# Position rows split once into two rounded parts and picked by a 0/1 matrix with 57 rows per tile, x loaded first

## The edit

The position and bias rows of all 19 tiles (18 patch tiles and the class tile) are laid into 57 partitions, copied by ScalarE to a rounded part `pos_hi`, and VectorE forms the remainder `pos_lo`. The 0/1 matrix now has 57 rows for each of 19 tiles (554 KB, before 3 KB) and is copied by ScalarE to the rounded type. The position of a tile is two F32R products behind the six products with the patch weights, before it was one float32 product ahead of them. The class tile's product moves behind the first pair of tiles, the first patches are loaded right behind the weights, and the rounds of the embedding are written out for TensorE instead of looped.

```diff
--- before.py
+++ after.py
@@ -28,6 +28,7 @@
 TILES = (S + 1) // 2
 PATCH_TILES = NPATCH // 2
 XSLOT = 6
+NPOS = 3 * (PATCH_TILES + 1)
 SP1 = S + 1
 
 HC = H // DC
@@ -87,7 +88,8 @@
         psum = ctx.enter_context(nc.psum_tensor("psum", [P, 8, 512], F32))
 
 
-        w_in_sem = sem("patch_weights_in")
+        w_in_sem, pos_in = sem("patch_weights_in"), sem("positions_in")
+        pos_hi_ready, pos_ready = sem("pos_hi_ready"), sem("pos_ready")
         c_in = sem("constants_in")
         wq_in = sem("attention_weights_in")
         first_base_in, base_in = sem("first_base_in"), sem("base_in")
@@ -130,8 +132,11 @@
         early = ExitStack()
         xs = early.enter_context(nc.sbuf_tensor("xs", [P, XSLOT, KP, P], F32))
         wp = early.enter_context(nc.sbuf_tensor("wp", [P, KP, D], F32))
-        posb_s = early.enter_context(nc.sbuf_tensor("posb_s", [3, PATCH_TILES + 1, D], F32))
-        sel_s = early.enter_context(nc.sbuf_tensor("sel_s", [3, 2, P], F32))
+        pos_raw = early.enter_context(nc.sbuf_tensor("pos_raw", [NPOS, D], F32))
+        pos_hi = early.enter_context(nc.sbuf_tensor("pos_hi", [NPOS, D], F32R))
+        pos_lo = early.enter_context(nc.sbuf_tensor("pos_lo", [NPOS, D], F32R))
+        sel_raw = early.enter_context(nc.sbuf_tensor("sel_raw", [NPOS, PATCH_TILES + 1, P], F32))
+        sel_s = early.enter_context(nc.sbuf_tensor("sel_s", [NPOS, PATCH_TILES + 1, P], F32R))
         raw_qkv = early.enter_context(nc.sbuf_tensor("raw_qkv", [P, DC, 3 * D], F32))
         raw_o = early.enter_context(nc.sbuf_tensor("raw_o", [P, DC, D], F32))
         raw_g = early.enter_context(nc.sbuf_tensor("raw_g", [P, DC, E], F32))
@@ -291,9 +296,9 @@
                              ).then_inc(x_in[n], 16)
 
             sp.dma_start(wp[:], w_patch).then_inc(w_in_sem, 16)
-            sp.dma_start(posb_s[:], posb).then_inc(w_in_sem, 16)
-            sp.dma_start(sel_s[:], sel).then_inc(w_in_sem, 16)
             load_x(0)
+            sp.dma_start(pos_raw[:], posb.rearrange("k t d -> (k t) d")).then_inc(pos_in, 16)
+            sp.dma_start(sel_raw[:], sel).then_inc(pos_in, 16)
             sp.dma_start(hid[:, PATCH_TILES:PATCH_TILES + 2, :], base[0:2 * P].rearrange("(i p) d -> p i d", p=P)
                          ).then_inc(first_base_in, 16)
             sp.dma_start(ident[:], ident_d).then_inc(c_in, 16)
@@ -357,10 +362,11 @@
                 return mm(dst, l_hi, r_lo, start=False, stop=stop)
 
 
-            def position(tile):
-                if isinstance(tile, int):
-                    return posb_s[:, tile, :]
-                return posb_s[:, bass.ds(tile, 1), :].rearrange("p o d -> p (o d)")
+            def position(dst, tile, start):
+
+                rows = sel_s[:, tile, :]
+                mm(dst, rows, pos_hi[:], start=start, stop=False)
+                return mm(dst, rows, pos_lo[:], start=False, stop=True)
 
             def embed(n, slot, loads):
 
@@ -368,9 +374,11 @@
                 after(pe, emb_read, n - (PB - 1))
                 for j in range(2):
                     dst = embed_bank(slot)[:, j, :]
-                    mm(dst, sel_s[:, 0, :], position(n * 2 + j), start=True, stop=False)
                     for c in range(KP):
-                        last = mm(dst, xs[:, 2 * slot + j, c, :], wp[:, c, :], start=False, stop=c == KP - 1)
+                        mm(dst, xs[:, 2 * slot + j, c, :], wp[:, c, :], start=c == 0, stop=False)
+                    if isinstance(n, int) and n == 0:
+                        pe.wait_ge(pos_ready, 2)
+                    last = position(dst, n * 2 + j, False)
                 last.then_inc(emb_ready, 1)
 
             def turn(n, others=(P, P)):
@@ -384,17 +392,15 @@
                                                    normed[0:r, j, c * P:(c + 1) * P], ident[0:r, 0:r])
                 last.then_inc(normed_used, 1)
 
-            pe.wait_ge(w_in_sem, 48)
-
-            mm(psum[:, CLASS_BANK, 0:D], sel_s[:, 1, :], position(PATCH_TILES), start=True, stop=True
-               ).then_inc(class_ready, 1)
+            pe.wait_ge(w_in_sem, 16)
             for n in range(PB):
                 embed(n, n, 1)
                 if n == 0:
+                    position(psum[:, CLASS_BANK, 0:D], PATCH_TILES, True).then_inc(class_ready, 1)
                     pe.wait_ge(c_in, 80)
                 else:
                     turn(n - 1)
-            with pe.Fori(1, ROUNDS) as r:
+            for r in range(1, ROUNDS):
                 for n in range(PB):
                     embed(r * PB + n, n, r + 1)
                     turn(r * PB + (n - 1))
@@ -640,6 +646,9 @@
                        [(feat_tb[:, :, bass.ds(n * 4 + 4 * PATCH_PAIRS, 4), :],
                          turned_bank(1).rearrange("p c j (t b) -> p c (j t) b", b=B))])
 
+            act.wait_ge(pos_in, 32)
+            copy(pos_hi[:], pos_raw[:]).then_inc(pos_hi_ready, 1)
+            copy(sel_s[:], sel_raw[:]).then_inc(pos_ready, 1)
             for n in range(PB):
                 if n:
                     embedded(n - 1, n - 1)
@@ -977,6 +986,8 @@
 
                 normalised(n * 3, n, tiles, lambda: after(dve, normed_used, n), normed_ready)
 
+            dve.wait_ge(pos_hi_ready, 1)
+            tt(out=pos_lo[:], in0=pos_raw[:], in1=pos_hi[:], op=ALU.subtract).then_inc(pos_ready, 1)
             dve.wait_ge(class_ready, 1)
             dve.wait_ge(first_base_in, 16)
             dve.wait_ge(c_in, 80)
@@ -1204,10 +1215,12 @@
     for n, part in enumerate(parts(slopes[:, None] * k.astype(np.float32)[None, :])):
         left[S + 3 + n] = 1
         right[S + 3 + n] = part
-    sel = np.zeros((3, 2, P), np.float32)
-    sel[0, :, :B] = 1
-    sel[1, :, B:] = 1
-    sel[2, 0, :] = 1
+    sel = np.zeros((3, PATCH_TILES + 1, PATCH_TILES + 1, P), np.float32)
+    for tile in range(PATCH_TILES + 1):
+        sel[0, tile, tile, :B] = 1
+        sel[1, tile, tile, B:] = 1
+        sel[2, tile, tile, :] = tile < PATCH_TILES
+    sel = sel.reshape(NPOS, PATCH_TILES + 1, P)
     mask = (np.arange(P)[:, None] // HD % QUAD == np.arange(QUAD)[None, :]).astype(np.float32)
     iota = np.broadcast_to(np.arange(E, dtype=np.float32), (P, E)).copy()
     return {"sel": sel, "ident": np.eye(P, dtype=np.float32), "bias_l": left, "bias_r": right.reshape(NBIAS, -1),
```

## The program it belongs to

```python
patch_emb = jnp.einsum('bnd,de->bne', patches, W) + b      # (64, 36, 768) x (768, 256)
cls = jnp.broadcast_to(class_token, (B, 1, EMBED))
emb = jnp.concatenate([cls, patch_emb], axis=1) + pos_emb  # this is where the change acts
...
h = jnp.concatenate([emb, txt], axis=1)
h = h + attn(_layernorm(h), W_Q, W_K, W_V, W_O)
h = h + ffn(_layernorm(h), w_gate, w_in, w_out)
```

## Baseline

| what | value |
|---|---|
| time, median of 3 executions | 825.55 us (825.14 to 827.14) |
| the profiled execution: its time, its span | 824.3 us, 822.5 us |
| TensorE matmul (PE) busy | 759.3 us, 92% of the span |
| VectorE (DVE), ScalarE (ACT), GpSimd (POOL) busy | 608.4, 464.3, 398.7 us |
| DMA rate in the first three slices of 20.6 us | 293, 249, 115 GB/s |
| DMA of one slot of patches (768 KB), x9, from issue to landing | 8.0 us (median) |
| granted TensorE clock by slice of 20.6 us | 1.0 in the first four slices, 0.6 in the fifth |

### Its profile

The page is one execution under the profiler, slowest core; times in us unless marked ns, Lnnn a source line. Parts: engine busy times, 40 slices in busy tenths (PEclk is TensorE's granted clock), DMA queues, the critical chain, the costliest instruction groups (busy, mean ns, idle before and its releaser), DMA issues.

```text
span 822.5 us, 21967 instructions
## 1 busy us (share of the span) xinstructions
PE 759.3 (92%) x6803; PEld 575.6 (70%) x6803; DVE 608.4 (74%) x1811; ACT 464.3 (56%) x1398; POOL 398.7 (48%) x640
## 2 busy tenths in 40 slices
PE   5999699999999999999999999969999999999997
PEld 3777577767766776677667767647777777777774
DVE  0554377787778777877787778646888888888884
ACT  0443366676667666756675666534555555555553
POOL 0200244454445444544454445413777677676776
PEclk9999699999999999999999999757999999999999
DMA  9630002002011020020010200000000000000000
GB/s 293 249 115 0 2 2 104 2 2 102 0 41 61 0 102 0 0 102 0 23 79 0 102 0 0 1 1 4 18 19 19 19 15 18 20 20 17 15 20 24
DMA packets 13663, 33.09 MB, mean 40 GB/s; under 512 B 2159, under 2 KB 8818, under 8 KB 11581
## 3 DMA queue, kind: packets, MB, share of 16 engines
q1 hardware_dynamic: 13632, 32.70, 11.8%
HBM read 28.17 MB, written 4.52 MB: 40 GB/s over the span
## 4 chain that ended last, share of the span: by engine, by line
PE 28%; issue 24%; DVE 23%; POOL 12%; ACT 9%; DVEq 2%; DMA 1%; POOLq 0%; ACTq 0%; SPq 0%
PE psum L484 7%; PE psum L373 6%; POOL kbd_hi L845 5%; POOL kbd_lo L845 5%; DVE rowmax L1014 3%; PE psum L355 3%; DVE gtmp L1132 3%; ACT probs L690 2%; PE psum L357 2%; PE psum L356 2%; ACT pt L615 2%; DVE hid L1145 2%; PE psum L446 2%; ACT probs L699 2%; DVE stats L936 1%
## 5 line engine op out<-in xcount | busy, mean ns | idle before, releaser
L690 ACT ACTIVATE probs<-psum,rowmax 69x69 f32<-69x69 f32 x512 | 119.5, 312 | 110.1 <-DVE rowmax L1014 110.1
L864 POOL TENSOR_TENSOR rden<-recip,unit 69x128 f32<-69x128 f32 x128 | 51.2, 400 | 236.4 <-DVE recip L1032 236.4
L782 ACT ACTIVATE scaled<-psum,gtmp 128x256 f32<-128x256 f32 (+1 forms) x210 | 88.2, 471 | 57.3 <-DVE gtmp L1136 38.8
L355 PE MATMUL psum<-me_hi,x_h 128*128 128x512 f32 (+1 forms) x280 | 119.8, 428 | 0.1
L357 PE MATMUL psum<-me_lo,x_h 128*128 128x512 f32 (+1 forms) x280 | 111.3, 397 | 0.0
L356 PE MATMUL psum<-me_hi,x_l 128*128 128x512 f32 (+1 forms) x280 | 110.9, 396 | 0.0
L1014 DVE TENSOR_REDUCE rowmax<-psum 69x8 f32<-69x552 f32 x128 | 92.6, 723 | 8.9 <-PE psum L446 6.2
L458 PE MATMUL psum<-ident,probs 69*69 69x69 f32 x1024 | 94.6, 237 | 0.0
L1027 DVE TENSOR_REDUCE den<-probs 69x8 f32<-69x552 f32 x128 | 91.4, 714 | 0.0
L845 POOL TENSOR_TENSOR kbd_hi<-kt_hi,head_mask 128x280 fp32r<-128x280 f32 x128 | 83.5, 652 | 8.7 <-DVE kt_lo L1003 8.5
L615 ACT ACTIVATE pt<-psum 69x552 f32<-69x552 f32 x128 | 80.8, 631 | 11.3 <-PE psum L478 8.7
(11 more groups left out here) (106 smaller groups left out, 1709.9 us busy)
## 6 DMA issues: line engine op xcount, KB each, us to landing
win_s<-in_w_in SPq DMA_DIRECT2D x8, 1024.0 KB, 4.8
wout_s<-in_w_out SPq DMA_DIRECT2D x8, 1024.0 KB, 6.8
xs<-in_x_t SPq DMA_DIRECT2D x9, 768.0 KB, 8.0
out<-hid SPq DMA_DIRECT2D x69, 64.0 KB, 1.9
hid<-in_base SPq DMA_DIRECT2D x1, 1792.0 KB, 12.8
wp<-in_w_patch SPq DMA_DIRECT2D x1, 768.0 KB
raw_qkv<-in_w_qkv SPq DMA_DIRECT2D x1, 768.0 KB, 8.2
hid<-in_base SPq DMA_DIRECT2D x1, 256.0 KB, 8.7
```

The lines of the kernel that those rows point to most:

```text
L355: mm(dst, l_hi, r_hi, start=start, stop=False)
L690: nc.scalar.activation(probs[:, c, (QUAD + h) * SP1:(QUAD + h) * SP1 + S], psum[0:S, 2 * c + 1, h * SP1:h * SP1 + S], ACT.Exp, bias=rowmax ...
L782: nc.scalar.activation(scaled[0:rows, e - DVE_E, :], psum[0:rows, e2, (e % 2) * D:(e % 2 + 1) * D], ACT.Copy, scale=gtmp[0:rows, 6 + j, e: ...
```

## On the chip

New time over old: 1.0107, so slower.

The changed kernel takes 835.48 us (median, 833.16 to 840.25), the kernel before 825.39 us beside it: a ratio of 1.0107, with a 95% interval of 1.0079 to 1.0135, or 10 us slower. The profiled execution took 833.16 us with a span of 831.4 us.

What follows compares the result with a forecast made beforehand. The prediction took TensorE's products and turns to set the pace from first patches to last tile. From 825.55 us it took 4.0 us for positions, added 0.6 us for late patches and zero for the start: 822.1 us, range 820.0 to 825.0.

Steps and rivals of the forecast that it cites:

- The saving on the positions: Embedding: two rounded products bring a tile's position from 0.62 to 0.40 us, saving 18 x 0.22 = 4.0 us.
- The rival feared most: Embedding: changing between rounded and float32 products drains TensorE 0.3 us a tile, 5.4 us; with late patches 829 us; slower 0.06.
- the start: Before the first position sum: matrix load (1.9 us) and rounding (2.4 us) end near the first tile's six products; zero, +/-1 us.
- The late patches: Embedding: the matrix load delays the expert load and patches behind it; the fourth pair may wait for one transfer, costing 0.6 us.

## Looking back

### Why the prediction was wrong

The prediction was 822.1 us, from 4.0 us saved on the positions, a start that costs nothing, and 0.6 us off for late patches. The changed kernel took 835.48 us beside 825.39 us. Two causes of about 5 us each make the 10 us: the 0/1 matrix comes late, net of what the positions save, and in the expert stage, untouched by the change, collisions of GpSimd with VectorE, about as many as before, bunch up in some tiles, and there TensorE has to wait.

- **The saving on the positions was right.** A position was forecast at 0.40 us and took 0.43 us, and a pair of tiles with its turn fell from 7.69 to 7.26 us, 0.22 us a tile as forecast. From the first pair to the last the embedding took 57.52 us instead of 60.70 us. The rival feared most, a drain of TensorE between rounded and plain float32 products, isn't there: the position's first product takes 0.31 us with the change of shape, its second 0.12 us.
- **The step that failed is the start, forecast at zero, give or take 1 us.** The matrix was priced at 1.9 us, its bytes at the 293 GB/s of the first slice. From issue to landing it took 14.91 us: in the trace's packet records its 57 rows of 9,728 bytes begin 5.12 us behind the issue, for which the sum had no term, and then go three at a time for 9.32 us, from 7.25 to 16.57 us, while the DMA engines are busy for 0.36 of the stretch from 12 to 15 us. With ScalarE's rounding of 2.21 us behind it (forecast at 2.4), TensorE stood idle for 7.16 us in its first pair, its clock fell to 1.2 GHz, and the second tile's products took 5.42 us instead of 2.79 us. The first pair was embedded 6.94 us later than before, though the first patches had landed 2.95 us earlier. With the matrix padded to 64 rows, more bytes, it landed 3.97 us earlier at a DMA share of 1.03, the first pair came 5.26 us earlier, and no difference to the kernel before could be measured (ratio 1.0018, 0.9986 to 1.0049). Even so the first pair was 1.68 us later than before, since the rounding still held TensorE for 2.51 us: the start would have missed its forecast with 64 rows too. The Trainium skill, "DMA: Bandwidth & Descriptors", in the section "Why a DMA increments its semaphore by 16 and not by 1", says that such a load is split over the largest number of engines up to 16 that divides its rows: 3 for 57, 16 for 64. The trace agrees: three packets at a time with 57 rows, mostly 14 to 16 with 64.
- **The late patches cost nothing.** The 0.6 us were for one wait of the fourth pair. The expert load that stands ahead of its patches was indeed issued 6.07 us later (30.37 against 24.30 us), but TensorE waited for no patches behind its first product.
- **A late first pair is paid in full.** With only such a delay put into the kernel before, 5.68 us on the first pair were still 5.68 us at the last and 5.93 us at the expert stage. In the changed kernel the saving gives back 3.18 of 6.94 us; 3.76 us are left at the last pair. With GpSimd's long instructions taken out of the expert stage, where that stage takes nearly the same in both, the changed kernel is 5.2 us slower than the kernel before (813.23 against 807.99 us); by this, 10.1 - 5.2 = 4.9 us belong to the expert stage. The split is rough, for the whole kernels scatter (the kernel before from 821.17 to 830.55 us in 17 executions), and the padded matrix alone brought the median down by 8.0 us, from 835.48 to 827.44 us, with 3.88 us of it at the beginning of the expert stage.
- **The step that was missing is the expert stage.** It took 278.04 us before and 284.91 us after in the profiled executions. There, VectorE's gate instructions on 8 columns take 0.28 us, or up to 0.98 us when a GpSimd instruction of 0.7 to 0.9 us runs beside them; with GpSimd's instructions cut to a few columns they take 0.28 to 0.29 us always, each tile takes 7.09 us, and the stage takes 262 to 264 us in both kernels. The collisions aren't more than before: of the four gate instructions directly ahead of the one that TensorE needs, 65 in 35 tiles are caught before and 67 after. Before, they are spread evenly, two in each of 28 tiles and four in none, and TensorE hardly waits (1.2 us). After, five tiles have all four caught and six have none. Each tile with all four falls into a step of 8.5 to 8.6 us from tile to tile, where 7.35 us is usual, the steps next to these are 7.1 to 7.5 us and don't give that back, and TensorE's waits are 8.2 us. The Trainium skill, "SBUF — State Buffer", in "Who interferes with whom", says that GpSimd and some of VectorE's instructions hold a shared port for a whole instruction and shut each other out. The trace agrees in the wait: 0.95 us against 0.28 us, ending 0.03 us behind GpSimd's instruction. It doesn't show who took the port first, since VectorE is held although its recorded start lies up to 0.085 us ahead of GpSimd's.
- **Why the collisions bunch up.** Within 0.04 us the fourth tile ran alike before and after, until ScalarE came 0.24 us sooner after the change, which put GpSimd's instruction onto an earlier one of VectorE's. Two idle copies, one idle subtraction and TensorE's loop written out, put into the kernel before with its first pair only 0.29 us later, gave the same early ScalarE and the same collision, and made that kernel slower by a ratio of 1.0062 (1.0032 to 1.0092), 4 to 5 us. So edits that delay next to nothing are enough to account for the second half of the loss. That they act by where the programs lie is a guess that no run tests by itself. Which of the added instructions does it, and what holds ScalarE back for 0.27 us in the kernel before, stays open; so do about 1.4 us of the first half.

### What to carry to other kernels

Count the rows of a load before its bytes: a load whose rows divide badly can take several times its bytes' time (here 9.32 us instead of 1.9), and when it gates the first product the whole chain behind it starts late, at a lower clock. A stage that the change doesn't touch can still move when it holds two engines in a fine race; look in the profile before for small instructions of one shape with uneven mean times (here 342 and 701 ns), and don't forecast to within half a per cent where they stand ahead of the bottleneck's wait. To compare two versions of another stage, take the race out of both.

### What the runs showed of the hardware that was not expected

- 541.5 KB in 57 rows took 14.91 us from issue to landing; 608 KB in 64 rows were there 3.97 us earlier.
- The first patches landed at 7.15 us instead of 10.10 us, though they were issued only 0.69 us earlier; the position rows, which stood ahead of them in 3 rows of 19,456 bytes, now follow. That this order is the reason was not tested.
- The first of VectorE's gate instructions on 8 columns took 0.93 to 0.98 us where GpSimd began its instruction 0.03 to 0.085 us behind it (17 cases), and 0.28 to 0.29 us where GpSimd began 0.089 us or more behind it (143 cases).
- In the six kernels with GpSimd's work whole, 65 to 67 of the 140 last gate instructions of the expert stage took over 0.4 us, whatever the stage's length (278.04 to 289.04 us). All four of a tile did in no tile of the shortest stage and in eight of the longest, and each such tile fell into a step of about 8.5 us.
- Three idle instructions and a written-out loop, none on the chain of waits, made a kernel of 828 us slower by 0.62%.
